# Two graph stages on sixteen graphs: residual, input statistics and score products moved

## The diff under test

- The residual, which was a section of its own (R), is taken up by VectorE tile by tile inside a later section, the "guest" of the section F or E that the table GUEST names: gains first, then sums; GpSimd adds the offset at the head of that section. The gained rows go to the buffer hs, the sums to x. Only the last pair's last residual stays in R.
- The input is loaded to a buffer of its own (xin), as soon as the residual of layer 1 has read the old one, and the output is stored from x. The residual of layer 1 reads xin and writes x.
- The statistics of graph 1's next input stand in K(1,3) of the pair before, with a statistics buffer of their own, and its normalisation in F(0,0). That of block 1's input for graph 1 goes from the section N into F(0,2). Where a normalisation stood within F, ScalarE now does it in H for layers 0 and 1.
- Layers 2 and 3: h is now the stationary operand (W_left and W_right come untransposed), so that a product can cover a left and a right block. A row tile's five blocks are split in groups of 2 and 3 blocks; before, there were 2, 2, 3, 4 blocks (left) and 4, 3, 2, 2 (right) for row tiles 0 to 3.
- ScalarE takes up the normalisation of layers 1 to 3 after the second product of the next E section; four biased buffers instead of two; GpSimd splits the third weight after the root.
- The first pair is written out as well; the loop runs the six between. The scratch for dynamic DMA is set to 1024.

```diff
-        out += [("F", 0, l)] + [("X", 1, 0)] * (l == 0) + [("H", 0, l)] + [("Z", 1, 0)] * (l == 0)
+        out += [("F", 0, l)] + [("H", 0, l)] + [("Z", 1, 0)] * (l == 0)
...
+        out += [("X", 1, 0)] * none_left(l, last)
...
-BESIDE = {(0, 0): (1, 0), (1, 1): (0, 1), (1, LAYERS - 1): (0, 0)}
+BESIDE = {(1, 1): (0, 1), (0, 2): (1, 1), (1, LAYERS - 1): (0, 0)}
...
+GUEST = {("F", 0, 0): (1, LAYERS - 1), ("F", 1, 1): (0, 1), ("E", 0, 2): (1, 1), ("E", 1, LAYERS - 1): (0, LAYERS - 1)}
+NORM_AT = 1
+GAIN_AT, SUM_AT = (0, 1, 1, 2), (3, 4, 5, 5)
...
+    def group_width(kind, t):
+        first = [2, 2, 3, 3][t]
+        return (first if kind == "UA" else NT + 1 - first) * P
+    def group_of(m, kind, t, c):
+        both = m.rearrange("p (side c) s -> p side c s", side=2)
+        if (kind, t) == ("UA", 0) or (kind, t) == ("UB", NT - 1):
+            return both[:, :, c, t * P:(t + 1) * P]
+        if kind == "UA":
+            return both[:, 0, c, 0:group_width(kind, t)]
+        return both[:, 1, c, S - group_width(kind, t):S]
...
+        xin = [sb(f"xin{b}", [P, NT, D]) for b in range(2)]
...
-        RING = 2
+        RING = 4
...
-            with eng.Fori(0, PAIRS - 1) as it:
+            for s in LOOP:
+                run(*s, 0, False)
...
+        def guest_of(s, b, l, it):
+            if (s, b, l) not in GUEST or (l == 0 and in_first(it)):
+                return None
+            return (*GUEST[(s, b, l)], ago(it, l == 0))
...
+                if s == "R" and l == 1 and not last:
+                    for h, tiles in enumerate(HALVES):
+                        sp.wait_ge(resid_done.sem, resid_done.at(it, (b, l, tiles.stop - 1)))
+                        load_x(b, it + 1, h)
...
-                        sp.dma_start(rows[:, tiles, :], n[:, tiles, :]).then_inc(stored[b].sem, 16)
-                        if not last:
-                            load_x(b, it + 1, h)
+                        sp.dma_start(rows[:, tiles, :], xs[b][:, tiles, :]).then_inc(stored[b].sem, 16)
...
-                        side = int(kind == "UR")
-                        if i == 0:
-                            pe.wait_ge(mhi_done.sem, mhi_done.at(it, (b, l, (side + 1) * NC - 1)))
-                            pe.wait_ge(mlo_done.sem, mlo_done.at(it, (b, l, (side + 1) * NC - 1)))
+                    if kind in ("UA", "UB"):
+                        if kind == "UA" and i == 0:
+                            pe.wait_ge(mhi_done.sem, mhi_done.at(it, (b, l, 2 * NC - 1)))
+                            pe.wait_ge(mlo_done.sem, mlo_done.at(it, (b, l, 2 * NC - 1)))
                         cols = slice(i * P, (i + 1) * P)
-                        to = slice(0, max((i + 1) * P, MIN_COLS)) if side == 0 else slice(min(i * P, S - MIN_COLS), S)
                         dst = open_bank(job, it, last)
-                        split_product(dst[:, to], [(mhi[:, side * NC + c, cols], mlo[:, side * NC + c, cols],
-                                                    hthi[b][:, c, to], htlo[b][:, c, to])
-                                                   for c in range(NC)]).then_inc(full[kind].sem, 1)
+                        split_product(dst[:, 0:group_width(kind, i)],
+                                      [(hthi[b][:, c, cols], htlo[b][:, c, cols], group_of(mhi, kind, i, c), group_of(mlo, kind, i, c))
+                                       for c in range(NC)]).then_inc(full[kind].sem, 1)
...
-                        act.wait_ge(stored[b].sem, stored[b].at(it - b, "o"))
+                        act.wait_ge(gain_done.sem, gain_done.at(ago(it, b), (b, LAYERS - 1, NT - 1)))
+                src = xin[b] if ph == 0 else xs[b]
...
+                if s == "H" and soft and beside_of("F", b, l, it, last):
+                    normalise_x(*beside_of("F", b, l, it, last), it, last)
...
+                        if i == NORM_AT:
+                            normalise(*((0, l) if b else (1, l - 1)), it)
...
-                        if i == 2 * NT - 1 and beside:
-                            normalise_x(*beside, it, last)
+                        if i == 2 and (b, l) == (0, 0) and not in_first(it):
+                            normalise_x(1, 0, it, last)
...
+                if s == "L" and not (l in EXPL and b == 0 or l in (1, 2) and b == 1):
+                    normalise(b, l, it)
...
+            def gain(b, l, t, it):
+                if t == 0:
+                    dve.wait_ge(gb_in.sem, gb_in.at(it, l))
+                dve.wait_ge(norm_done.sem, norm_done.at(it, (b, l, t)))
+                dve.tensor_tensor(hs[:, t, :], n[:, t, :], gb[:, 0, :], ALU.mult).then_inc(gain_done.sem, 1)
+            def residual(b, l, t, it):
+                if l == 1 and t == 0:
+                    dve.wait_ge(stored[b].sem, stored[b].at(ago(it, 1), "o"))
+                dve.wait_ge(affine_done.sem, affine_done.at(it, (b, l, t)))
+                dve.scalar_tensor_tensor(out=xs[b][:, t, :], in0=hs[:, t, :], scalar=0.0, in1=(xin if l == 1 else xs)[b][:, t, :],
+                                         op0=ALU.max, op1=ALU.add).then_inc(resid_done.sem, 1)
...
+                        for t in range(NT):
+                            if guest and GAIN_AT[t] == i:
+                                gain(guest[0], guest[1], t, guest[2])
+                        for t in range(NT):
+                            if guest and SUM_AT[t] == i:
+                                residual(guest[0], guest[1], t, guest[2])
...
+                    for t in range(NT):
+                        if guest:
+                            gain(guest[0], guest[1], t, guest[2])
+                    if (b, l) == (0, 0) and not in_first(it):
+                        offset_x(1, 0, x_turn(it, 1, 0))
...
+                        if guest and 1 <= i <= NT:
+                            residual(guest[0], guest[1], i - 1, guest[2])
...
+                        ua, ub = (source_of(k, b, l, t) for k in ("UA", "UB"))
+                        if t == 0:
+                            dve.tensor_tensor(e[:, t, 0:P], ua[:, P:2 * P], adjs[b][:, t, 0:P], ALU.mult)
+                            dve.tensor_tensor(lower[:, t, :], ua[:, 0:P], upper[:, t, :], ALU.mult).then_inc(left_done.sem, 1)
+                            dve.wait_ge(full["UB"].sem, full["UB"].at(it, (b, l, t)))
+                            dve.tensor_tensor(e[:, t, P:S], ub[:, 0:S - P], adjs[b][:, t, P:S], ALU.mult).then_inc(right_done.sem, 1)
...
+                        if b == 1 and none_left(l, last):
+                            stats_x(1, 0, t, it)
...
+            def affine(b, l, it):
+                pool.wait_ge(gb_in.sem, gb_in.at(it, l))
+                for t in range(NT):
+                    pool.wait_ge(gain_done.sem, gain_done.at(it, (b, l, t)))
+                    pool.tensor_tensor(hs[:, t, :], hs[:, t, :], gb[:, 1, :], ALU.add).then_inc(affine_done.sem, 1)
...
+                if guest:
+                    affine(*guest)
...
+                    if b == 1:
+                        split_w(2, (l + 1) % LAYERS, it)
```

More of the change, by code:

```diff
@@ L42, with none_left @@
 MIN_COLS = 256
+def none_left(l, last):
+    return l == LAYERS - 1 and not last
 def sections(last):
@@ L59, in sections, with ago, __init__ @@
         out += [("T", 0, nxt)] * (not none_next) + [("K", 1, l)] + [("E", 0, nxt)] * (nxt in SOFT and not none_next) + ends[1]
+        out += [("X", 1, 0)] * none_left(l, last)
     return out
 AHEAD = [("X", 0, 0), ("Z", 0, 0), ("T", 0, 0), ("E", 0, 0)]
-BESIDE = {(0, 0): (1, 0), (1, 1): (0, 1), (1, LAYERS - 1): (0, 0)}
+BESIDE = {(1, 1): (0, 1), (0, 2): (1, 1), (1, LAYERS - 1): (0, 0)}
+GUEST = {("F", 0, 0): (1, LAYERS - 1), ("F", 1, 1): (0, 1), ("E", 0, 2): (1, 1), ("E", 1, LAYERS - 1): (0, LAYERS - 1)}
+NORM_AT = 1
+GAIN_AT, SUM_AT = (0, 1, 1, 2), (3, 4, 5, 5)
+def ago(it, turns):
+    it, earlier = it if isinstance(it, tuple) else (it, 0)
+    return (it, earlier + int(turns))
 class Signal:
-    def __init__(self, ctx, nc, name, keys, step=1, ahead=0):
+    def __init__(self, ctx, nc, name, keys, step=1, ahead=0, lead=0):
         self.sem = ctx.enter_context(nc.semaphore(name))
@@ L80, in __init__ @@
         assert len(self.index) == len(keys)
-        self.turn, self.step, self.ahead = len(keys), step, ahead
+        self.turn, self.step, self.ahead, self.lead = len(keys), step, ahead, lead
     def credit(self, eng):
         if self.turn > self.ahead:
-            eng.sem_inc(self.sem, (self.turn - self.ahead) * self.step)
+            eng.sem_inc(self.sem, (self.turn * (1 + self.lead) - self.ahead) * self.step)
     def at(self, it, key, back=0):
-        return (it + 1) * (self.turn * self.step) + (self.index[key] + 1 - back) * self.step
+        it, earlier = it if isinstance(it, tuple) else (it, 0)
+        return (it + 1) * (self.turn * self.step) + (self.index[key] + 1 - back + (self.lead - earlier) * self.turn) * self.step
 def program(nc, x, adj, adj_t, wl, bl, ws, bs, wr, br, ln_w, ln_b, w_left, w_right, w_lin, b_lin, ln_a, ln_b2, norm_t, out):
```

(78 more changed lines are left out.)

102 lines of the change are left out of this document (54 added, 48 removed).

## The program it belongs to

```python
def layer(h, params):                       # block 0: kernel layers 0 and 1
    u = einsum('bid,bjd->bij', h, h) / temper
    delta = softmax(u) * adjacency
    attn = delta / (sum(delta) + 1e-10)
    hl, hs, hr = h @ wl.T + b_l, h @ ws.T + b_s, h @ wr.T + b_r
    ctx = (attn * upper) @ hl + diag(attn) * hs + (attn * lower) @ hr
    return relu(norm(ctx) * g + beta)

for l in range(2):                          # block 1: kernel layers 2 and 3
    m_left, m_right = h @ W_left[l].T, h @ W_right[l].T
    u_left, u_right = h @ m_left.T / temper, h @ m_right.T / temper
    u = u_left * triu(adj) + u_right * triu(adj, 1).T
    p = exp(u) * adj
    h = relu(norm((p / (sum(p) + 1e-10)) @ (h @ W_lin[l].T + b_lin[l])) * ln_a[l] + ln_b[l])

h = maximum(layernorm(x), 0);  x = x + block0(h, adj)
h = maximum(layernorm(x), 0);  x = x + block1(h, adj)
```

## Baseline

| | before |
|---|---|
| time, median of 3 | 2727.66 us (2727.33 to 2727.73) |
| profiled execution, its own time | 2726.34 us |
| span of the profiled execution | 2724.6 us |
| granted TensorE clock, mean | 0.983 |
| TensorE matmul busy | 2563.4 us (94%) |
| TensorE weight load busy | 2413.6 us (89%) |
| VectorE busy | 1890.5 us (69%) |
| GpSimd busy | 1485.7 us (55%) |
| ScalarE busy | 1171.8 us (43%) |

### One profiled run, no edit

The page is one execution under the profiler, slowest core; times in us unless marked ns, Lnnn a source line. Parts: engine busy times, 40 slices in busy tenths (PEclk is TensorE's granted clock), DMA queues, the critical chain, the costliest instruction groups (busy, mean ns, idle before and its releaser), DMA issues.

```text
span 2724.6 us, 43464 instructions
## 1 busy us (share of the span) xinstructions
PE 2563.4 (94%) x14496; PEld 2413.6 (89%) x14496; DVE 1890.5 (69%) x4324; ACT 1171.8 (43%) x2116; POOL 1485.7 (55%) x1485
## 2 busy tenths in 40 slices
PE   7999989999899998999989999899998999999997
PEld 7989879899898998989989899898998989989896
DVE  4786767857678576785667856678576785677756
ACT  3434444444434443444434444334443344443443
POOL 4565455654456544565545655456554565555645
PEclk9999999999999999999999999999999999999999
DMA  4110121111211012110221101211012110121111
GB/s 152 36 35 21 64 97 36 36 30 59 92 36 36 30 64 88 36 36 30 64 88 36 36 30 64 88 36 36 30 64 88 36 36 30 64 89 33 35 30 33
DMA packets 88579, 139.94 MB, mean 51 GB/s; under 512 B 4848, under 2 KB 71920, under 8 KB 88304
## 3 DMA queue, kind: packets, MB, share of 16 engines
q1 hardware_dynamic: 88304, 136.60, 15.6%
HBM read 124.00 MB, written 12.58 MB: 50 GB/s over the span
## 4 chain that ended last, share of the span: by engine, by line
PE 71%; DVE 16%; issue 7%; ACT 3%; POOL 3%; DVEq 1%; ACTq 0%; POOLq 0%
PE bank L425 67%; PE bank L467 3%; DVE biased L716 2%; DVE n L950 2%; DVE e L816 2%; DVE stats L735 1%; DVE x L955 1%; DVE rmax L749 1%; ACT n L698 1%; DVE n L955 1%; DVE diag_scratch L759 1%; ACT whi L575 1%; POOL linlo L980 1%; PE bank L526 1%; ACT n L592 1%
## 5 line engine op out<-in xcount | busy, mean ns | idle before, releaser
L425 PE MATMUL bank<-whi,hThi 128*128 128x384 f32 x1536 | 523.3, 341 | 28.6 <-DVE biased L716 15.6
L425 PE MATMUL bank<-wlo,hThi 128*128 128x384 f32 x1536 | 517.1, 337 | 0.0
L425 PE MATMUL bank<-whi,hTlo 128*128 128x384 f32 x1536 | 516.8, 336 | 0.0
L980 POOL TENSOR_TENSOR vlo<-biased,vhi 128x384 fp32r<-128x384 f32 x256 | 254.9, 998 | 284.1 <-ACT vhi L580 283.4
L999 POOL TENSOR_TENSOR hTlo<-hTf,hThi 128x512 fp32r<-128x512 f32 x192 | 251.8, 1321 | 195.6 <-DVE hThi L788 195.6
L425 PEld LDWEIGHTS bank<-whi,hThi 128*128 128x128 f32 x1536 | 288.7, 188 | 39.5 <-DVE biased L716 22.4
L425 PEld LDWEIGHTS bank<-wlo,hThi 128*128 128x128 f32 x1536 | 288.8, 188 | 1.3
L425 PEld LDWEIGHTS bank<-whi,hTlo 128*128 128x128 f32 x1536 | 288.4, 188 | 0.0
L425 PE MATMUL bank<-hThi,vhi 128*128 128x256 f32 (+2 forms) x768 | 255.9, 333 | 27.5 <-issue 22.1
L975 POOL TENSOR_TENSOR wlo<-wraw,whi 128x1152 fp32r<-128x1152 f32 x99 | 262.5, 2683 | 8.3 <-ACT whi L575 8.3
L1042 POOL TENSOR_TENSOR e<-e,lower 128x128 f32<-128x128 f32 x128 | 92.4, 722 | 317.1 <-DVE e L848 317.1
(11 more groups left out here) (127 smaller groups left out, 6476.0 us busy)
## 6 DMA issues: line engine op xcount, KB each, us to landing
adjT<-in_adj_t_dram SPq DMA_DIRECT2D x16, 1024.0 KB, 8.0
adj<-in_adj_dram SPq DMA_DIRECT2D x16, 1024.0 KB, 10.3
x<-in_x_dram SPq DMA_DIRECT2D x32, 384.0 KB, 4.7
out_dram<-n SPq DMA_DIRECT2D x32, 384.0 KB, 3.2
wraw<-in_L_gnn_Wl_dram SPq DMA_DIRECT2D x17, 576.0 KB, 5.9
wraw<-in_L_gnn_Wr_dram SPq DMA_DIRECT2D x17, 576.0 KB, 4.7
wraw<-in_L_gnn_Ws_dram SPq DMA_DIRECT2D x17, 576.0 KB, 4.1
wraw<-in_L_gnn_W_left_dram SPq DMA_DIRECT2D x16, 576.0 KB, 4.9
```

Of the source, the lines that this page charges most:

```text
L425: ins = pe.matmul(dst, a, c, start=(k == 0), stop=(k == total - 1))
L980: pool.tensor_tensor(dst, biased[:, biased_done.index[(b, l, i)] % RING, :], hi.bitcast(F32), ALU.subtract).then_inc(vlo_done.sem, 1)
```

## Measured

New time over old: 0.9757, so faster.

| | before | changed |
|---|---|---|
| time, median | 2727.69 us (2727.33 to 2729.62, 4 runs) | 2662.1 us (2659.97 to 2662.4, 4 runs) |
| span of the profiled execution | 2724.6 us | 2658.2 us |
| TensorE matmul busy | 2563.4 us | 2537.8 us |
| idle of TensorE, the difference of the two rows above | 161.2 us | 120.4 us |

The ratio is 0.9757 (95% interval 0.9745 to 0.9769): 65.6 us less. I had forecast 113 us less.

What follows compares the result with a forecast made beforehand. TensorE, busy 94% of the span, was taken to bound the kernel. Savings of 56 + 14 + 14 + 4 + 33 = 121 us, less 8 us for VectorE's work in new places, gave 2615 us, range 2585 to 2665.

Steps and rivals of the forecast that it cites:

- the pause before the transposes of graph 1: Transposes of the odd input wait for its normalisation; with earlier statistics, seven waits of about 8 us should go: 56 us.
- the slow clock: Transposes and matmuls after that pause run slowly; without the pause 2 us a pair should come back, 14 us in all.
- two more buffers: Four biased buffers instead of two might give 4 us.
- columns: Layers 2 and 3: five-block grouping narrows 576 score matmuls from 512 to 384 columns, 33 us, all on TensorE's path.
- 8 + 2 us of the forecast: Per pair: about 8 us for the wait before the odd input's transposes, 2 us for the slow clock after it.
- The second pause: At the first explicit score product, 22.1 us; taking VectorE's gains and residuals up between the low parts should return about 14 us.
- The 8 us taken off for new places: Deduction of 8 us: F(0,0) and F(1,1) carry VectorE's gains ahead of bias additions, and some products wait for banks.

## Afterwards

### Why the prediction was right in its direction and too large

The forecast was 2615 us, 113 us less than before; measured are 65.6 us less, 2662.1 us. It named four sources: the pause before the transposes of graph 1 (56 us, and 14 us for the slow clock behind it), a pause before the first score product of layers 2 and 3 (14 us), two more buffers for the values with their bias (4 us), and 33 us of columns; 8 us were taken off for new waits. The first was priced far too high and the second far too low, and the two errors cancelled in part: that the total came out within its range owes something to luck.

In what follows, T(b,l) is the section of TensorE that transposes the input of layer l for graph b of a pair; E and F, with the same two numbers, are the two that follow it, in layers 2 and 3 the products with the left and right weights and the score products, in layer 0 (F) the value products. By the starts of the transposes over the whole span (66.4 us shorter in the profiled executions), the two stretches from T(0,0) to T(0,1) gave 20.1 us, the two with the pauses before the score products, T(0,2) to T(1,2) and T(1,3) to the next T(0,0) (in the last pair to the end), 53.5 us, and T(0,1) to T(1,1) and T(0,3) to T(1,3) 10.2 us; the other two, T(1,1) to T(0,2) and T(1,2) to T(0,3), took 17.4 us back.

**The main cause of the gain.** TensorE waited for VectorE's residuals in two places, and the change takes them out of the way there. In E(0,2) VectorE did four gains and four sums (7.8 us) before the six low parts that TensorE's score products need. Taken up between and behind the low parts, they shorten the stretch that holds E(0,2) and F(0,2) from 47.6 to 43.3 us a pair, and the one that ends in F(1,3) from 41.8 to 39.2 us. TensorE's waits ahead of the score products fell from 27.5 us (22.1 and 5.4 us by form) to 1.7 us. No run moves the residuals alone; the kernels without loops, which have no loop turn to save, show the same two steps (48.0 to 42.7 us and 41.8 to 39.1 us).

The narrower score groups are worth 26.4 us of the total (with the old groups put back the changed kernel took 2688.5 us), but not by themselves: alone they left the kernel before at 2727.3 us, since their first product needs all six low parts. Of the 26 us, 14 us lie in the stretches that hold the score products.

A further 24 us (65.6 - 41.8) come from the loop: written out without it, the kernel before takes 2695.0 us and the changed one 2653.2 us. At each turn VectorE of the kernel before stood idle for 5.8 us (34.7 us in six), in the stretch in which TensorE then waited for it; the changed kernel stands for 3.4 us, five times. The forecast did not name the loop.

**The step that failed** is that the pause of 8 us before the transposes of graph 1 would turn into time. The pause did go, but not the work behind it. Outside the loop that stretch, from T(0,0) to T(0,1), takes 81.3 us before and 81.6 us changed: nothing gained from an earlier normalisation. What ends it is VectorE's list in F(0,0), which has bias additions, masking, diagonals and, now or just before, the gains and sums of the last layer. TensorE simply waits one step further on: 16.0 us for bias additions at the transposes and 16.3 us for the last low part of the values, both near zero before. In the loop 4.2 us a pair were left, which is the cheaper loop turn. In the first pair the normalisation stands behind the value products, and the first two stretches grew from 76.0 to 81.1 us.

That VectorE is the cause was shown from two sides. With its gains and sums of that guest on one column of 384 the changed kernel took 2634.9 us, and the stretch from T(0,0) to T(0,1) 77.2 us a pair: 9.0 us less than in the kernel before, near the 8 + 2 us of the forecast. The pause was worth its price only with VectorE's own work there gone too. With only GpSimd's offsets on one column, and VectorE's work whole, the kernel took 2636.2 us: its four gains ran in 2.16 us instead of 3.79 us. So it is VectorE's own work, and the holding of it by GpSimd beside it, which costs about as much. The wait for the last low part stayed in both (12.7 and 17.2 us); it was not taken apart further.

**The slow clock** was to give 14 us and gave nothing on the whole: the mean granted clock is 0.985 after 0.983. Around the pause of 8.2 us 3.4 us of clock were missing, half of it while TensorE had nothing to do; with three pauses of 1.6, 0.5 and 2 us 3.4 us were missing again, most of it while it had work. The size of 2 us a pair was about right: with VectorE's gains and sums on one column the stretch from T(1,0) to T(0,1) lost 4.6 us a pair, of which 2.7 us were waits, and the mean granted clock rose from 0.985 to 0.990.

**The columns** were priced at 33 us. The whole time moved by 26.4 us, the four stretches that hold the score products by 14.4 us. The error is in what was taken for granted: that the columns lie on TensorE's path by themselves.

**The second pause** was priced too low. The forecast took 14 of its 22.1 us and left out 5.4 us of waits at the other score products and the slow clock behind it. With the old groups put back, so without the columns, the two stretches were still 49.0 us shorter over the span than in the kernel before. The windows of the third pair show the clock: before, behind the pause; then changed, at T(0,2) and at the score products (us from and to, length, busy times with counts, granted clock, DMA share, GB/s):

```profile
874.00:880.00 6.00, 5.81 (x27) 5.26 (x28) 4.70 (x16) 0.26 (x1) 3.39 (x7) 0.72 0.89 300
```

```profile
828.00:834.00 6.00, 4.84 (x23) 4.85 (x24) 4.52 (x11) 4.42 (x9) 0.96 (x1) 0.72 0.13 33
856.00:862.00 6.00, 5.81 (x40) 5.53 (x39) 2.58 (x5) 0.53 (x1) 5.86 (x12) 1.00 0.63 169
```

**The 8 us taken off for new places** were too few. T(0,2) now waits 1.48 us for a normalisation that was moved behind F(1,1), and its 12 transposes then take 2.81 us instead of 1.52 us in the third pair, where the kernel before waited 1.01 us behind them; the stretch before it grew by 0.7 us. The stretch from T(1,2) to T(0,3) grew by 1.5 us a pair, 11.9 us in all, where fewer columns should have shortened it; with the old groups it grew by 2.0 us. The traces show 1.6 us a pair there as waits for the low parts of the linear values:

```profile
875.13 0.41 PE L481 MATMUL bank<-linhi,attThi 128*128 128x386 f32 x1 [0.60 <-POOL linlo L1078]
876.54 0.42 PE L481 MATMUL bank<-linhi,attThi 128*128 128x386 f32 x1 [0.65 <-POOL linlo L1078]
```

These are two of the three waits in the timeline of TensorE in the context products of graph 0, layer 2, of the changed kernel's third pair (start us, us, in brackets the idle time before). Which part of the change makes those low parts late was only read from the order of the work, where the input statistics and their root now stand in F(0,2), and not tried. The 4 us for the two more buffers were not tried by themselves either.

### What to carry to other kernels

A pause of the busiest engine is a gain only if what it waits for gets shorter: before pricing a moved step, add up the work of the engine that ends the wait, from its last free moment to the release, and see whether the move takes anything out of it. Fewer columns on the busiest engine pay only where it does not then wait; try such a part together with the one that frees its inputs, since alone it may measure nothing. And compare a stretch inside a loop with the same stretch in a written-out iteration, as the two can differ by more than the change in question.

### What the hardware showed that I had not expected

- A turn of the program counter loop cost an engine that is far from idle some microseconds: VectorE stood 2.5 and 3.5 us with no releaser, and not at all in the same kernel written out, which was 32.5 us faster (2694.95 against 2727.41 us). In the changed kernel it was one stop of 3.4 us a turn and 8.9 us in all. The large loads were in flight during the second stop before (DMA share 0.99 from 704 to 708 us) and hardly any during that of the changed kernel (0.04 from 684 to 688 us), so a stop of 3.4 us needs no loads; whether they lengthened the stops before is open.
- VectorE's multiplication of 128x384 with both inputs in SBUF took 0.54 us beside a quiet GpSimd and 0.95 us beside a busy one (2.16 and 3.79 us for four). A small operation can be held for longer than a large one: the product of 128x4 that completes the root took 0.16 us before, and still does in graph 0 of layer 1. In graph 1 of that layer GpSimd's split of a weight now starts 0.06 us ahead of it, and it takes almost as long as that split (2.13 us went the same way before, to another product of 128x4). Timeline of the changed kernel, start us, us:

```profile
845.99 2.68 POOL L1073 TENSOR_TENSOR wlo<-wraw,whi 128x1152 fp32r<-128x1152 f32 x1
846.05 2.64 DVE L1036 TENSOR_TENSOR rs<-root,rec 128x4 f32<-128x4 f32 x1 [1.12 <-POOL root L1161]
```

- What a pause of TensorE cost in clock hung on where the low level fell. Around one of 8.24 us and around three of 1.6, 0.5 and 2.05 us the same 3.4 us of clock were missing, but half of the first fell in a window in which TensorE did nothing, and in the windows of the second it was busy for 3.80 and 6.00 us of 6.00. Cutting the long pause up into short ones gave no clock back.
